# Rounded wide query products for the last eight heads of a latent-attention kernel

**Profile.** The page is one execution under the profiler, slowest core; times in us unless marked ns, Lnnn a source line. Parts: engine busy times, 40 slices in busy tenths (PEclk is TensorE's granted clock), DMA queues, the critical chain, the costliest instruction groups (busy, mean ns, idle before and its releaser), DMA issues.

```text
span 1028.5 us, 24235 instructions
## 1 busy us (share of the span) xinstructions
PE 996.6 (97%) x9456; PEld 699.5 (68%) x9456; DVE 884.4 (86%) x1331; ACT 755.0 (73%) x1188; POOL 334.4 (33%) x468
## 2 busy tenths in 40 slices
PE   6989999999999999999999999999999999999988
PEld 3444544767776677777777777777777774868877
DVE  6999888999998999999999999999999943556633
ACT  2233439999988999999999999998888853437632
POOL 4982461322422434343333334343333211100000
PEclk9999999999999999999999999999999999999999
DMA  7663364999999999999999999999999997050000
GB/s 264 208 220 114 103 146 92 212 204 221 216 221 190 214 226 205 214 196 215 206 204 199 220 200 217 208 198 211 211 205 206 206 231 292 1 218 8 2 21 21
DMA packets 587473, 184.31 MB, mean 179 GB/s; under 512 B 569056, under 2 KB 575200, under 8 KB 586720
## 3 DMA queue, kind: packets, MB, share of 16 engines
q1 hardware_dynamic: 587088, 182.25, 84.5%
q10 hardware_dynamic: 272, 0.52, 0.1%
HBM read 39.07 MB, written 1.05 MB: 39 GB/s over the span
## 4 chain that ended last, share of the span: by engine, by line
PE 85%; DVE 6%; DMA 5%; ACT 2%; issue 1%; POOL 1%; POOLq 0%; DVEq 0%; ACTq 0%
PE ps_o L1395 11%; PE ps_o L1396 10%; PE ps_o L1399 10%; PE ps_s L1376 7%; PE ps_s L1377 7%; PE ps_s L1378 7%; DMA pt_both<-p_both 5%; PE ps_t L1376 3%; PE ps_t L1377 3%; PE ps_t L1378 3%; PE ps_t L1296 2%; PE ps_s L1273 2%; DVE qrot L936 1%; DVE qcos L946 1%; PE ps_t L1260 1%
## 5 line engine op out<-in xcount | busy, mean ns | idle before, releaser
L1035 DVE SCALAR_TENSOR_TENSOR p_both<-prob,p_both 128x1024 f16<-128x1024 f32 x256 | 315.4, 1232 | 8.6 <-ACT p_both L700 8.6
L710 ACT ACTIVATE prob<-sized,nrow 128x1024 f32<-128x1024 f32 x256 | 292.0, 1141 | 27.8 <-DVE p_both L1035 21.8
L700 ACT ACTIVATE p_both<-prob 128x1024 f16<-128x1024 f32 x256 | 270.6, 1057 | 25.2 <-DMA pt_both<-p_both 1.8
L1395 PE MATMUL ps_o<-kn,pt_both 128*128 128x128 f16 x2048 | 256.3, 219 | 4.2 <-DMA pt_both<-p_both 3.8
L1396 PE MATMUL ps_o<-kn,pt_both 128*128 128x128 f16 x2048 | 256.1, 219 | 0.0
L1046 DVE TENSOR_SCALAR_CACHE_REDUCE sized<-ps_s,against 128x1024 f32<-128x1024 f32 x170 | 217.6, 1280 | 11.8 <-PE ps_s L1378 10.7
L1395 PEld LDWEIGHTS ps_o<-kn,pt_both 128*128 128x128 f16 x2048 | 200.1, 98 | 39.4 <-DMA pt_both<-p_both 8.3
L1396 PEld LDWEIGHTS ps_o<-kn,pt_both 128*128 128x128 f16 x2048 | 200.4, 98 | 28.2
L573 POOL TENSOR_TENSOR pair_sum<-rsum 128x2 f32<-128x2 f32 x64 | 52.6, 821 | 414.3 <-ACT prob L710 414.3
L1399 PE MATMUL ps_o<-kn,pt_both 128*128 128x128 f16 x2048 | 156.1, 219 | 0.0
L1376 PE MATMUL ps_s<-kt,q_hi 128*128 128x512 f16 x340 | 128.9, 379 | 2.1 <-DVE qcos L946 2.1
(11 more groups left out here) (220 smaller groups left out, 1661.9 us busy)
## 6 DMA issues: line engine op xcount, KB each, us to landing
wgu_raw<-w_gu_dram SPq DMA_DIRECT2D x11, 512.0 KB, 7.6
wq_s<-wq_t_dram SPq DMA_DIRECT2D x16, 256.0 KB, 4.6
wot_s<-wo_t_dram SPq DMA_DIRECT2D x16, 256.0 KB, 2.8
kvr<-ctx_kv_dram SPq DMA_DIRECT2D x8, 512.0 KB, 6.2
pt_both<-p_both SPq DMA_TRANSPOSE x256, 4.1
kvr<-w_mix_dram SPq DMA_DIRECT2D x4, 1024.0 KB, 7.0
wkcq_s<-w_kcq_dram SPq DMA_DIRECT2D x16, 192.0 KB, 3.7
wdn_raw<-w_dn_dram SPq DMA_DIRECT2D x1, 2816.0 KB, 13.9
```

What stands on the lines that cost most here:

```text
L700: nc.scalar.mul(p_hi(n), prob[:, n % 2, :], PSCALE).then_inc(hi_done, 1)
L710: nc.scalar.activation(prob[:, n % 2, :], sized[:, n % KEPT, :], ACT.Exp, bias=nrow[:, i, :], scale=-1.0, accum_out=rsum[:, i, c:c + 1]).t ...
L1035: nc.vector.scalar_tensor_tensor(out=p_lo(n), in0=prob[:, n % 2, :], scalar=PSCALE, in1=p_hi(n), op0=ALU.mult, op1=ALU.subtract).then_inc( ...
L1395: nc.tensor.matmul(o, pt_hi[:, k, :], kn[:, b, p, 0, keys], start=(n % NCH + k == 0), stop=False)
```

**Timings so far.**

- median of 3 executions: 1033.61 us (1031.24 to 1034.96)
- profiled execution, its own time: 1030.64 us
- its span: 1028.5 us
- busy share of the span: TensorE, VectorE, ScalarE, GpSimd: 97%, 86%, 73%, 33%
- busy of 20 us, 80 to 100 us: TensorE, VectorE, ScalarE, GpSimd: 19.55, 19.41, 6.98, 4.36 us
- busy of 20 us, 120 to 140 us: the same: 20.00, 16.85, 8.54, 17.31 us
- start of the wide products of heads 10, 12 and 14: 104.62, 121.40, 137.98 us
- granted TensorE clock: 1.00 throughout
- one VectorE instruction on 128x512 float32, rope or weight halves: about 0.69 us, 0.60 to 0.64 from start to start

**Reference program.**

```python
q_hk = (hidden_q @ Wq.T).reshape(Bv, Sv, H, K)             # K = 128
q_big = jnp.einsum('bshk,hkq->bshq', q_hk, w_kc_q)          # 384 wide
q_big = _apply_rope(q_big, sin_q[None, :, None, :], cos_q[None, :, None, :])
...
q_r = jnp.einsum('bshq,hqr->bhsr', q_big, W_qr)             # R = 64
k_r = jnp.einsum('bld,hdr->bhlr', kv_r, W_kr)
scores = jnp.einsum('bhsr,bhlr->bhsl', q_r, k_r)
attn = jax.nn.softmax(scores, axis=-1)
ctx_c = jnp.einsum('bhsl,bld->bhsd', attn, kv_r)
ctx_lat = jnp.einsum('bhsd,hkd->bhsk', ctx_c, w_kc_kv)
ctx = ctx_lat.transpose(0, 2, 1, 3).reshape(Bv, Sv, H * K)
return ctx @ Wo.T
```

**Patch.** For heads 8 to 15 the wide product is done from rounded halves: ScalarE rounds the wide weights and the head product, GpSimd makes the weights' low half, VectorE the head product's, and TensorE does three rounded matmuls for each bank in place of one float32 matmul. In the rope of every head the cosine products and the additions of the first two banks become one instruction each, seven counted steps in place of nine. The largest value of a key piece is taken one head later. The value products of heads 14 and 15 stand behind the loop, before and after the first score chunk.

```diff
...
 SPLIT_FROM, SPLIT_EVERY = 7, 8
 SOON = 12
+LATE_VALUES = H - 2
+HALVED = 8
 EARLY_SIZES = 10
...
                 wq_lo = sb(st, "wq_lo", [P, 2, DC, P], F32R)
                 wq_hi = sb(st, "wq_hi", [P, 2, DC, P], F32R)
-                wkcq_s = sb(st, "wkcq_s", [P, 2, DCQ])
+                with ExitStack() as once:
+                    wkcq_s = sb(once, "wkcq_s", [P, 2, DCQ])
+                wkcq_lo = sb(st, "wkcq_lo", [P, 2, DCQ], F32R)
                 wkckv_s = sb(st, "wkckv_s", [P, 2, P])
...
                 cosq = sb(st, "cosq", [P, QC, S])
                 sinq = sb(st, "sinq", [P, QC, S])
-                qrot = sb(st, "qrot", [P, 2, QC, B * S])
+                qrot = sb(st, "qrot", [P, QC, B * S])
+                wkcq_hi = sb(st, "wkcq_hi", [P, 2, DCQ], F32R)
+                qhk_lo = sb(st, "qhk_lo", [P, B * S], F32R)
                 wkr_s = sb(st, "wkr_s", [P, 2, P])
                 qr_s = sb(st, "qr_s", [P, B * S])
-                qhk = sb(st, "qhk", [P, 2, B * S])
+                with ExitStack() as once:
+                    qhk = sb(once, "qhk", [P, 2, B * S])
+                qhk_hi = sb(st, "qhk_hi", [P, 2, B * S], F32R)
                 wqr_s = sb(st, "wqr_s", [P, 2, 2, QC, R])
...
                 nc.gpsimd.tensor_tensor(lrec[:, i, :], lsum[:, i, :], minus[:, :], ALU.pow).then_inc(lrec_ok, 1)
+            def wkcq_low(h):
+                pool.wait_ge(wkcqh_ok, h - HALVED + 1)
+                nc.gpsimd.tensor_tensor(wkcq_lo[:, h % 2, :], wkcq_s[:, h % 2, :], wkcq_hi[:, h % 2, :].bitcast(F32),
+                                        ALU.subtract).then_inc(wkcq_ok, 1)
+            for h in range(HALVED, H - 3):
+                wkcq_low(h)
             pool.wait_ge(power_ok, 4)
...
             for p in range(NP):
                 split_keys(p)
+                if p == 0:
+                    wkcq_low(H - 3)
+                if p == 2:
+                    wkcq_low(H - 2)
+            wkcq_low(H - 1)
...
             def take_qhk(h, i):
                 act.wait_ge(a_done, h + 1)
-                nc.scalar.copy(qhk[:, i, :], ps_t[:, 0, :]).then_inc(qhk_ok, 1)
+                dst = qhk if h < HALVED else qhk_hi
+                nc.scalar.copy(dst[:, i, :], ps_t[:, 0, :]).then_inc(qhk_ok, 1)
+            def round_wkcq(h, i):
+                act.wait_ge(wkcq_in[i], 16 * (h // 2 + 1))
+                nc.scalar.copy(wkcq_hi[:, i, :], wkcq_s[:, i, :]).then_inc(wkcqh_ok, 1)
...
             for p in range(H // 2 - 1):
                 round_wq(1, p + 2)
+                if 2 * p + 3 >= HALVED:
+                    round_wkcq(2 * p + 3, 1)
                 take_qhk(2 * p + 3, 1)
...
                     size("q", 2 * p - 2)
                     size("q", 2 * p - 1)
-                take_d(2 * p + 2)
+                if 2 * p + 2 < LATE_VALUES:
+                    take_d(2 * p + 2)
+                if p == 6:
+                    take_bound(1, 1, 1 + SOON)
                 take_qr(p)
                 if p == 4:
                     take_bound(0, 0, 1)
-                if p == 6:
-                    take_bound(1, 1, 1 + SOON)
                 if 2 * p + 4 < H:
                     round_wq(0, p + 3)
+                    if 2 * p + 4 >= HALVED:
+                        round_wkcq(2 * p + 4, 0)
                     take_qhk(2 * p + 4, 0)
-                take_d(2 * p + 3)
+                if 2 * p + 3 < LATE_VALUES:
+                    take_d(2 * p + 3)
                 take_qabs(p)
+            take_d(LATE_VALUES)
+            take_d(LATE_VALUES + 1)
...
                                         ALU.subtract).then_inc(wq_ok, 1)
+            def qhk_low(h, i):
+                dve.wait_ge(qhk_ok, h + 1)
+                nc.vector.tensor_tensor(qhk_lo[:, :], ps_t[:, 0, :], qhk_hi[:, i, :].bitcast(F32),
+                                        ALU.subtract).then_inc(rest_ok, 1)
             wq_low(0, 0)
...
                 def by_cosine(c):
-                    nc.vector.tensor_tensor(q[:, c], q[:, c], cosq[:, c, :].unsqueeze(1).to_broadcast([P, B, S]),
-                                            ALU.mult).then_inc(rope, 1)
+                    table = cosq[:, c, :]
+                    nc.vector.tensor_tensor(q[:, c], q[:, c], table.unsqueeze(2).to_broadcast(
+                        [P, c.stop - c.start, B, S]), ALU.mult).then_inc(rope, 1)
...
                     nc.vector.tensor_tensor(o[:, c], q[:, c], r[:, c], ALU.add).then_inc(rope, 1)
+                pair, last = slice(0, 2), slice(2, 3)
                 dve.wait_ge(b_done, QC * h + 1)
...
                 dve.wait_ge(b_done, QC * h + 2)
                 by_sine(0, whole, whole).then_inc(rope, 1)
-                dve.wait_ge(rope, done + 1)
-                by_cosine(1)
                 dve.wait_ge(rope, done + 2)
-                by_cosine(0)
+                by_cosine(pair)
                 dve.wait_ge(b_done, QC * h + 3)
...
                 by_sine(2, high, low).then_inc(rope, 1)
                 dve.wait_ge(rope, done + 3)
-                add(1)
+                add(pair)
                 dve.wait_ge(rope, done + 4)
-                add(0)
-                dve.wait_ge(rope, done + 5)
-                by_cosine(2)
-                dve.wait_ge(rope, done + 8)
-                add(2)
+                by_cosine(last)
+                dve.wait_ge(rope, done + 6)
+                add(last)
...
             dve.wait_ge(tab_in, 32)
             q_rope(0)
-            for p in range(NP):
+            for p in range(NP + 1):
                 wq_low(p + 2, p % 2)
                 q_rope(p + 1)
-                largest_key(p)
+                if p + 2 >= HALVED:
+                    qhk_low(p + 2, p % 2)
+                if p:
+                    largest_key(p - 1)
             dve.wait_ge(kmax_ok, NP)
             nc.vector.tensor_reduce(kmax[:, NP:NP + 1], kmax[:, 0:NP], AX_X, ALU.max).then_inc(kmax_ok, 1)
-            for h in range(NP + 2, NP + 4):
+            for h in range(NP + 3, NP + 4):
                 wq_low(h, h % 2)
                 q_rope(h - 1)
+                qhk_low(h, h % 2)
...
                 wq_low(h, h % 2)
                 q_rope(h - 1)
+                qhk_low(h, h % 2)
             back_to_scores(1, 1, 1 + SOON, 1 + SOON, 4)
...
                     dve.wait_ge(nrow_done, n // NCH - 1)
                 h = head_of(n)
+                if n == 3:
+                    dve.wait_ge(d_done, H)
                 if n >= KEPT:
...
                 pe.wait_ge(wq_ok, h + 1)
-                if not first:
+                if h > HALVED:
+                    pe.wait_ge(rest_ok, h - HALVED)
+                elif not first:
                     pe.wait_ge(qhk_ok, h)
...
             def q_wide(h, i, k, first=False):
-                pe.wait_ge(wkcq_in[i], 16 * k)
+                if h < HALVED:
+                    pe.wait_ge(wkcq_in[i], 16 * k)
+                else:
+                    pe.wait_ge(wkcq_ok, h - HALVED + 1)
                 pe.wait_ge(qhk_ok, h + 1)
                 for k, c in enumerate(ROPE_TURNS):
                     if not first:
-                        pe.wait_ge(rope, ROPE_STEPS * (h - 1) + (6, 7, 9)[k])
-                    nc.tensor.matmul(ps_s[:, c, :], wkcq_s[:, i, c * P:(c + 1) * P], qhk[:, i, :],
-                                     start=True, stop=True).then_inc(b_done, 1)
+                        pe.wait_ge(rope, ROPE_STEPS * (h - 1) + (5, 5, 7)[k])
+                    cols = slice(c * P, (c + 1) * P)
+                    if h < HALVED:
+                        last = nc.tensor.matmul(ps_s[:, c, :], wkcq_s[:, i, cols], qhk[:, i, :], start=True, stop=True)
+                    else:
+                        nc.tensor.matmul(ps_s[:, c, :], wkcq_hi[:, i, cols], qhk_hi[:, i, :], start=True, stop=False)
+                        nc.tensor.matmul(ps_s[:, c, :], wkcq_lo[:, i, cols], qhk_hi[:, i, :], start=False, stop=False)
+                        if k == 0:
+                            pe.wait_ge(rest_ok, h - HALVED + 1)
+                        last = nc.tensor.matmul(ps_s[:, c, :], wkcq_hi[:, i, cols], qhk_lo[:, :], start=False, stop=True)
+                    last.then_inc(b_done, 1)
...
                 q_wide(2 * p + 2, 0, p + 2)
                 q_head(2 * p + 3, 1)
-                value_weights(2 * p + 2)
+                if 2 * p + 2 < LATE_VALUES:
+                    value_weights(2 * p + 2)
                 q_rotated(p)
...
                     pe.wait_ge(m_done, k - SLOTS + 1)
                 elif k == 0:
-                    pe.wait_ge(qhk_ok, H)
+                    pe.wait_ge(rest_ok, H - HALVED)
                     pe.wait_ge(qr_ok, H // 2 - 1)
...
                 last.then_inc(pv_done, 1)
+            value_weights(LATE_VALUES)
             scores(0)
+            value_weights(LATE_VALUES + 1)
             scores(1)
...
```

More of the change, by code:

```diff
@@ L74 @@
 ROPE_TURNS = (1, 0, 2)
-ROPE_STEPS = 9
+ROPE_STEPS = 7
 NQT = B * H * TPH
@@ L239, in build @@
         qhk_ok = sem("qhk_ok")
```

(8 more changed lines are left out.)

**Outcome.** The edit cost 0.59% of the run time.

The changed kernel takes 1038.56 us (median of 8 executions, 1037.38 to 1042.45) against 1033.24 us (median of 8, 1030.32 to 1035.27) for the kernel before, a ratio of 1.0059 with a 95% interval of 1.0042 to 1.0076. It is slower by 5.3 us.

The account below looks back on a forecast made before the run. It took a loop of about 17 us per pair of heads to bound the query stage, with GpSimd's late low half delaying its end: 1033.6 + 1.4 = 1035.0 us, range 1031.2 to 1037.8.

Parts of the forecast that it names:

- Its mechanism: End of query stage: GpSimd makes the last head's low half behind all eight key splits; last wide product near 150, not 147.56 us.
- a gain that it counted behind it: Behind the last wide product's start: value product no longer there and rope about 0.15 us shorter; rope ends 1.5 us late.
- the stops between the splits: GpSimd's key splits start some 2 us later, stop for two more heads' rounding, and end near 149 instead of 142.49 us.
- The loop of a pair of heads: Query stage: VectorE's new subtraction closes a loop of about 17 us per pair, 16.6 to 16.9 before; little won.
- the 0.70 us forecast: TensorE, query heads: nine rounded matmuls take 2.07 us instead of 2.77, giving 0.70 us per changed head, 5.6 over eight.
- The rope 0.15 us shorter: Last rope, end of the query stage: about 0.15 us shorter than before.
- Nothing absorbed the shift: Behind the query stage TensorE is full, so the shift stays: 1033.6 + 1.4 us.
- slack of over 2 us for ScalarE's later sums: ScalarE's later weight sums have over 2 us to spare before VectorE needs the first exponents.
- The slower outcome that the prediction named: The late last head also delays the first exponents by the full 4 us, giving 1037.6 us; slower had chance 0.28.

Follow-up runs that it names:

- GpSimd never waits between the splits: Changed kernel with GpSimd's three last low halves behind the second, fifth and seventh key split; 1034.0 us, ratio 1.0007 against the kernel before.

**Why the prediction was wrong.**

The prediction said 1035.0 us, at most 1037.8, and most likely within 0.3% of before; measured were 1038.56 against 1033.24 us. Its mechanism was the main cause, but sized too small; a gain that it counted behind it did not come, and one cost was missing. It had the last rope, and with it the second score chunk, 1.5 us late (1.4 in its sum), and that chunk was 5.53 us late: of the 4.0 us between, 2.3 are in the start of the last wide product and 1.7 in the stretch behind that start.

**Main cause: GpSimd made the low half of the last head's wide weights behind all eight key splits, and TensorE stood still for it.** TensorE waited 3.78 us, and the product started at 152.33 us instead of 147.56. Moving that one GpSimd instruction behind the fifth split brought the kernel from 1038.56 to 1033.61 us, while all of VectorE's added work stayed. The prediction named this wait. It had the product start near 150 us, 2.3 us too early, and the term that was mis-sized is the stops between the splits. The splits with their two stops took 33.7 us (117.44 to 151.12) against 27.3 us before, 6.3 us more, where the prediction's numbers left room for 4.5. The stops, in which GpSimd waited for ScalarE's rounding and then made a low half, lasted 4.5 us (120.56 to 125.10) and 3.1 us (131.53 to 134.64).

**Behind the start of the product: a gain that did not come, and a missing cost, the half clock.** From that start to the second score chunk it took 8.99 us; the prediction had about 7.3, where the kernel before took 8.23. It credited 0.9 us to the value product moved away and to a shorter rope. With GpSimd never waiting between the splits, at full clock, the stretch took 8.05 us, so 0.2 us of that credit was there. The other 0.9 us, up to 8.99, go with the slow clock, for which the sum had no term: it treated a wait as lost time and nothing more. The granted clock fell to a mean of 0.60 in the 4 us from 152 us, the first matmuls of the product came 0.43 us apart instead of 0.23, and VectorE's rope stood 0.59 us between its first two instructions waiting for the second bank.

**The loop of a pair of heads: right in kind, a little low.** The prediction put it at about 17 us with the new subtraction in it and said that little would be won. Measured from wide product to wide product of heads 8, 10, 12 and 14: 17.6, 17.6 and 17.2 us, against 17.3, 16.8 and 16.6 before. Heads 9, 11 and 13, whose products do not wait, gave back less than the 0.70 us forecast: for head 13 it took 2.41 us from the start of the product to the second matmul behind it, against 2.91 us before. In heads 8, 10, 12 and 14 a wait of 1.13 us on the subtraction took more than the shorter product gave. TensorE was ready for the last wide product at 148.55 us, 1.0 us later than the kernel before had started it, with one value product fewer ahead of it. In the kernel in which GpSimd never waits between the splits the product still started only at 148.60 us, behind the same waits on the subtraction, and that kernel stayed at 1034.0 us.

**The rope 0.15 us shorter: it was not.** Paired, the cosine and the addition save 0.05 to 0.06 us each (with all wide products back in float32: 1.27 us start to start instead of 1.32, 1.14 instead of 1.20), but the paired cosine starts 0.12 us later behind the first sine product (1.32 us instead of 1.20), so the whole rope took 6.62 us, as before. It now needs both sine products, the second of which stands right ahead of it; that this is the reason is argued from the program, not tested.

**Nothing absorbed the shift: right.** The prediction said that TensorE is full behind the query stage, so that a shift stays. The second score chunk was 5.53 us late, the last matmuls over the weighted keys 5.50 us. Its slack of over 2 us for ScalarE's later sums was right as well. ScalarE, kernel before and changed kernel, then the first use that VectorE makes of the exponents:

```profile
161.40 1.15 ACT L710 ACTIVATE prob<-sized,nrow 128x1024 f32<-128x1024 f32 x1 [0.55 <-DVE nrow L1054]
```

```profile
168.20 1.13 ACT L748 ACTIVATE prob<-sized,nrow 128x1024 f32<-128x1024 f32 x1
```

```profile
166.52 1.22 DVE L1035 SCALAR_TENSOR_TENSOR p_both<-prob,p_both 128x1024 f16<-128x1024 f32 x1
```

```profile
172.05 1.22 DVE L1082 SCALAR_TENSOR_TENSOR p_both<-prob,p_both 128x1024 f16<-128x1024 f32 x1
```

The first exponents came 6.80 us late. The last 1.3 us of it were ScalarE's sums (VectorE's row maxima were done at 166.91 us), but VectorE took the exponents up 5.53 us late, just as the second score chunk. The slower outcome that the prediction named, first exponents 4 us late and 1037.6 us, is therefore the nearer one: the late last head did delay them, by more than 4 us, for the reasons above. The moved value products were not the reason: with them back in the loop the kernel still took 1037.09 us.

**What to carry to other kernels.**

Before work goes to an idle engine, look at the place it gets in that engine's line and at what that place waits for: GpSimd was busy a third of the time, and one instruction behind eight others cost 5.0 us by the medians. Cutting a product on TensorE pays only if the loop it stands in is TensorE's; here each cut product needed a low half from VectorE, and the loop through it was longer than before (17.2 to 17.6 us against 16.6 to 17.3 for two heads). Where a wait of TensorE brings the granted clock down, as the 3.78 us did here, count the wait plus the slower matmuls behind it.

**What the runs showed of the hardware.**

The granted clock fell behind a short wait in the middle of a busy stage. In the changed kernel TensorE did almost nothing from 148.55 to 152.33 us, and its next matmuls of 512 columns ran 0.43 us apart (1.2 GHz) before they came back to 0.23 us (2.4 GHz); with the value products back in the loop, a wait of 2.88 us did the same. The Trainium skill, page "TensorE: Matmul & The Clock Gate", section "Part 1: The HAM clock gate", says that the throttled clock is the default and that activity releases it, with 1.2 and 2.4 GHz as its two states; these traces agree, by 0.43 against 0.23 us.

The length of the tail and the granted clock differ together from one profiled execution to the next. Behind the last matmuls over the weighted keys the profiled executions took 180.1 us (kernel before, and the one in which GpSimd never waits between the splits), 184.2 us (changed kernel) and 186.0 us (all wide products back in float32). In the three stretches below, together 40 us, the changed kernel (first) has granted clocks under 1.00, the kernel before has none:

```profile
940.00:960.00 20.00, 18.46 (x199) 16.97 (x199) 11.25 (x27) 11.87 (x26) 0.00 (x0) 0.91 0.00 1
980.00:990.00 10.00, 6.68 (x53) 6.48 (x53) 3.69 (x9) 9.50 (x16) 0.75 (x2) 0.90 0.01 2
990.00:1000.00 10.00, 10.00 (x36) 8.04 (x35) 2.77 (x4) 1.14 (x2) 0.00 (x0) 0.76 0.00 0
```

```profile
940.00:960.00 20.00, 18.63 (x224) 16.83 (x224) 12.07 (x28) 12.87 (x30) 0.00 (x0) 1.00 0.01 2
980.00:990.00 10.00, 8.17 (x38) 6.57 (x39) 3.19 (x5) 3.60 (x6) 0.00 (x0) 1.00 0.00 0
990.00:1000.00 10.00, 10.00 (x72) 9.35 (x71) 3.00 (x6) 2.01 (x5) 0.00 (x0) 1.00 0.15 54
```

That the clock makes the difference is argued, not tested. The kernel with the slowest tail has the lowest median (1031.83 us), so a single span says less than the place of a common point such as the last chunk.

Some of VectorE's small scale instructions ran up to six times longer beside GpSimd's splits. VectorE's timeline, changed kernel and then the one in which GpSimd never waits between the splits and has finished by then:

```profile
149.95 1.21 DVE L1059 TENSOR_SCALAR unscale<-power 128x12 f32<-128x12 f32 x1
```

```profile
149.69 0.23 DVE L1060 TENSOR_SCALAR unscale<-power 128x12 f32<-128x12 f32 x1
```

1.21 us against 0.23 us for 12 columns; it ended at 151.16 us, as GpSimd's subtraction did (149.97 us and 1.15 us long). In the changed kernel and the two that moved only the last low half or only the value products, seven of these instructions took 0.29 to 1.21 us, and each ended within 0.04 us of the end of a GpSimd instruction. The Trainium skill, page "SBUF — State Buffer", section "Who interferes with whom", says that a `tensor_scalar` in a two-port mode and a GpSimd instruction exclude each other for the whole instruction; these two lines agree with that, by their common end; that VectorE's instruction was in such a mode no run here shows. In the changed kernel it was hidden behind TensorE's wait. With the last low half moved up and nothing else, it was not: the six scale instructions took 2.17 us instead of 1.14, and the last rope began behind them.
